# Routed blocks whose second-layer weights come by DMA, final places written with the rows, the weight split moved to the shared stage, and 71 blocks for 72

**Profile.** The page is one execution under the profiler, slowest core; times in us unless marked ns, Lnnn a source line. Parts: engine busy times, 40 slices in busy tenths (PEclk is TensorE's granted clock), DMA queues, the critical chain, the costliest instruction groups (busy, mean ns, idle before and its releaser), DMA issues. The chain is left out here.

```text
span 2723.1 us, 48920 instructions
## 1 busy us (share of the span) xinstructions
PE 2264.5 (83%) x11724; PEld 1830.0 (67%) x11724; DVE 2138.2 (79%) x4622; ACT 1706.0 (63%) x2947; POOL 912.7 (34%) x798
## 2 busy tenths in 40 slices
PE   3997988499999898789999985647777899999970
PEld 2995965377777698577898862225555677777750
DVE  7665964588888887888888889766676699999968
ACT  1552334488888744888888862413433588888865
POOL 0000000377777500000000004047777465666650
PEclk9997999799999999999999976868888899999985
DMA  3000000244445393000000002001111122222219
GB/s 144 0 0 1 0 19 0 83 121 121 121 119 121 95 214 96 0 8 0 1 1 1 0 0 70 0 28 50 51 52 50 47 83 80 78 79 81 83 58 370
DMA packets 139127, 172.05 MB, mean 63 GB/s; under 512 B 16364, under 2 KB 93432, under 8 KB 137912
## 3 DMA queue, kind: packets, MB, share of 16 engines
q1 hardware_dynamic: 117048, 126.70, 16.9%
q0 software_dynamic: 17408, 36.21, 3.9%
q10 hardware_dynamic: 4608, 8.39, 0.8%
HBM read 105.63 MB, written 65.60 MB: 63 GB/s over the span
## 5 line engine op out<-in xcount | busy, mean ns | idle before, releaser
L253 PE MATMUL bank<-t 128*128 128x512 f32 (+1 forms) x2232 | 906.2, 406 | 80.4 <-POOL t L1152 20.8
L255 PE MATMUL bank<-t 128*128 128x512 f32 (+1 forms) x2232 | 865.8, 388 | 0.0
L254 PE MATMUL bank<-t 128*128 128x512 f32 (+1 forms) x2232 | 864.9, 387 | 0.0
L253 PEld LDWEIGHTS bank<-t 128*128 128x128 f32 x2232 | 431.0, 193 | 200.1 <-issue 54.3
L255 PEld LDWEIGHTS bank<-t 128*128 128x128 f32 x2232 | 428.8, 192 | 83.9
L254 PEld LDWEIGHTS bank<-t 128*128 128x128 f32 x2232 | 431.6, 193 | 65.8
L2169 POOL DMA_INDIRECT outs_scratch<-t x288 | 292.8, 1017 | 214.1 <-DMA outs_scratch<-t 109.7
L1564 ACT ACTIVATE t<-bank,t 128x512 f32<-128x512 f32 (+1 forms) x504 | 292.8, 639 | 60.6 <-PE bank L255 39.1
L1934 POOL DMA_INDIRECT rows_scratch<-t x256 | 260.7, 1018 | 186.7 <-DVE t L1971 105.7
L1158 POOL TENSOR_TENSOR t<-t 128x512 fp32r<-128x512 f32 x192 | 261.8, 1370 | 112.6 <-ACT t L1112 112.6
L1152 POOL TENSOR_TENSOR t<-t 128x512 fp32r<-128x512 f32 x32 | 56.4, 1763 | 509.6 <-ACT t L1122 509.6
(11 more groups left out here) (258 smaller groups left out, 3938.9 us busy)
## 6 DMA issues: line engine op xcount, KB each, us to landing
t<-mask_scratch SPq DMA_DIRECT2D x192, 256.0 KB, 3.3
rows_scratch<-t SPq DMA_DIRECT2D x72, 264.0 KB, 5.1
t<-rows_scratch SPq DMA_DIRECT2D x72, 264.0 KB, 2.9
t<-outs_scratch SPq DMA_DIRECT2D x32, 512.0 KB, 10.2
X<-xT_dram SPq DMA_DIRECT2D x8, 1024.0 KB, 14.3
out_dram<-X ACTq DMA_DIRECT2D x32, 256.0 KB, 8.0
t<-ffn_dram SPq DMA_DIRECT2D x9, 512.0 KB, 3.5
outs_scratch<-t POOLq DMA_INDIRECT x288, 2.2
```

The costliest lines, as they stand in the source:

```text
L253: nc.tensor.matmul(dst, w_low, x_high, start=start, stop=False)
L254: nc.tensor.matmul(dst, w_high, x_low, start=False, stop=False)
L255: return nc.tensor.matmul(dst, w_high, x_high, start=False, stop=stop)
```

**Starting point.**

| what | before |
|---|---|
| time, median of 3 | 2723.55 us |
| the profiled execution's own time | 2725.19 us |
| span of its profile | 2723.1 us |
| TensorE busy | 2264.5 us (83%) |
| VectorE busy | 2138.2 us (79%) |
| ScalarE busy | 1706.0 us (63%) |
| GpSimd busy | 912.7 us (34%) |
| mean granted TensorE clock | 0.918 of full speed |
| shared stage, GpSimd's 256 indirect DMAs | issued from 1801.1 to 2141.7 us |
| of that, their mean length, and waits on "issue" | 1018 ns each; 73.3 us in 230 waits |

**Reference program.**

```python
def _L1_ffn_ref(x, Wr, W1s, b1s, W2s, b2s, W1p, b1p, W2p, b2p):
    B, S, D, F, E, K = (8, 1024, 128, 512, 8, 2)      # here x is 128 x 128 x 128
    gelu = lambda t: jax.nn.gelu(t, approximate=False)
    shared = gelu(x @ W1s + b1s) @ W2s + b2s
    rw = jax.nn.softmax(x @ Wr, axis=-1)
    topw, topi = jax.lax.top_k(rw, K)
    topw = topw / jnp.sum(topw, axis=-1, keepdims=True)
    mask = jnp.sum(jax.nn.one_hot(topi, E, dtype=topw.dtype) * topw[..., None], axis=-2)
    h = gelu(jnp.einsum('bsd,edf->bsef', x, W1p) + b1p)
    priv = jnp.einsum('bsef,efd->bsed', h, W2p) + b2p
    routed = jnp.einsum('bsed,bse->bsd', priv, mask)
    return shared + routed

x = x + _L0_gnn_ref(_layernorm(x), ..., adj, ...)
x = x + _L0_ffn_ref(_layernorm(x), ...)
x = x + _L1_gnn_ref(_layernorm(x), adj, ...)
x = x + _L1_ffn_ref(_layernorm(x), ...)
```

**Change tried.**

- The block stage: the second matrix of a block's expert is copied within SBUF by a DMA on SyncE's queue, 512 KB a block and one block ahead; ScalarE copies the first matrix and the two biases as before. Row loads are issued three blocks ahead, behind it.
- Every row in `rows_scratch` carries the final place of its result. So the scatter sends two row tiles (ScalarE copies the second from the first), and VectorE's five small operations on ids a block become one copy, with a second one on GpSimd.
- 71 blocks for 72.
- The private experts' weights are split in the shared stage, in 16 halves, one every second group, by ScalarE (high) and VectorE (low); the shared expert's at the end of the router stage. GpSimd's splitting goes.
- The second router multiplies the turned group from the left, which gives the logits by tokens at once; the product by experts, its copy and its turning back go.
- The first router's turns and products are issued one group earlier. The stage that adds the graph network's result turns Y where it lies, in four banks, unrolled.

```diff
-BLOCKS = 2 * TOKENS // BLOCK + E1
+BLOCKS = (2 * TOKENS + E1 * (BLOCK - 1)) // BLOCK
...
-        outs_dram = nc.dram_tensor("outs_scratch", (2 * TOKENS + SLOTS, D), F32, kind="Internal").ap()
+        outs_dram = nc.dram_tensor("outs_scratch", (2 * TOKENS + 2 * BLOCK, D), F32, kind="Internal").ap()
...
-                    if t.has(4):
-                        g, v = t.group(4)
+                    if t.has(5):
+                        g, v = t.group(5)
...
+                    if t.has(4):
+                        turn(pe, *t.group(4), xn, psT, xn_ready, xnT_ready, t_done)
+                    if t.has(2):
+                        g, v = t.group(2)
...
-        fill = take(NQ, ROW)
+        fill = take(2, NQ, ROW)
...
-                with sp.Fori(0, BLOCKS) as j:
-                    sp.dma_start(rows_dram.rearrange("(n q p) c -> p n q c", p=P, q=NQ)[:, bass.ds(j, 1)],
-                                 fill).then_inc(s_fill, 16)
+                sp.wait_ge(fill_ready, 3)
+                block_rows = rows_dram.rearrange("(n q p) c -> p n q c", p=P, q=NQ)
+                with sp.Fori(0, BLOCKS // 2) as j:
+                    for u in range(2):
+                        sp.dma_start(block_rows[:, bass.ds(j * 2 + u, 1)], fill[:, u:u + 1]).then_inc(s_fill, 16)
+                if BLOCKS % 2:
+                    sp.dma_start(block_rows[:, BLOCKS - 1:BLOCKS], fill[:, 0:1]).then_inc(s_fill, 16)
...
+                for g in range(G):
+                    if g >= 4:
+                        pe.wait_ge(x_ready.sem, x_ready.done(g - 4))
+                    for b in range(NB):
+                        at = (g * NB + b) * P
+                        last = nc.tensor.transpose(psT[g % 4][:, b * P:(b + 1) * P], Y[:, at:at + P], ident)
+                    last.then_inc(t_done, 1)
...
-            @block.gpsimd
-            def _(pool):
-                for e in range(E1 + 1):
-                    part = parts(e)
-                    full = raw[:, e % 2, :].rearrange("p (l c) -> p l c", l=2)
-                    pool.wait_ge(s_raw[e % 2], 16 * (e // 2 + 1))
-                    nc.gpsimd.tensor_copy(part[:, :, 0, :], full).then_inc(high_ready, 1)
-                    pool.wait_ge(high_ready, e + 1)
-                    nc.gpsimd.tensor_tensor(part[:, :, 1, :], full, part[:, :, 0, :].bitcast(F32), ALU.subtract)\
-                        .then_inc(low_ready, 1)
...
+                dve.wait_ge(high_ready, 1)
+                nc.vector.tensor_tensor(shared[:, :, 1, :], shared_raw, shared[:, :, 0, :].bitcast(F32), ALU.subtract)
...
-                    if t.has(3):
-                        g, v = t.group(3)
-                        act.wait_ge(t_done.sem, t_done.done(g))
-                        act.wait_ge(r_done.sem, r_done.done(g - 2))
-                        nc.scalar.copy(xnT[:, v, :], psT[v][:, :]).then_inc(xnT_ready.sem, 1)
                     if t.has(2):
                         g, v = t.group(2)
-                        act.wait_ge(r_done.sem, r_done.done(g))
+                        act.wait_ge(t_done.sem, t_done.done(g))
                         act.wait_ge(l_done.sem, l_done.done(g - 2))
-                        nc.scalar.copy(lT[0:E1, v, :], psR[v][0:E1, :]).then_inc(lT_ready.sem, 1)
+                        nc.scalar.copy(xnT[:, v, :], psT[v][:, :]).then_inc(xnT_ready.sem, 1)
 
                 over_groups(act, body, ahead=4)
+                act.wait_ge(raw_loaded, 16)
...
-                    if t.has(0):
-
-                        g, v = t.group(0)
-                        pe.wait_ge(lT_ready.sem, lT_ready.done(g))
+                    if t.has(1):
+                        g, v = t.group(1)
+                        pe.wait_ge(xnT_ready.sem, xnT_ready.done(g))
                         pe.wait_ge(l_used.sem, l_used.done(g - 2))
-                    if t.has(2):
-
-                        g, v = t.group(2)
-                        pe.wait_ge(xnT_ready.sem, xnT_ready.done(g))
-                        pe.wait_ge(lT_ready.sem, lT_ready.done(g - 2))
-                        nc.tensor.matmul(psR[v][0:E1, :], cst("wr"), xnT[:, v, :], start=True, stop=True)\
-                            .then_inc(r_done.sem, 1)
-                    if t.has(0):
-
-                        g, v = t.group(0)
                         for b in range(NB):
-                            last = nc.tensor.transpose(psL[v][:, b * E1:(b + 1) * E1], lT[0:E1, v, b * P:(b + 1) * P],
-                                                       ident[0:E1, 0:E1])
+                            last = nc.tensor.matmul(psL[v][:, b * E1:(b + 1) * E1], xnT[:, v, b * P:(b + 1) * P],
+                                                    cst("wr"), start=True, stop=True)
...
-        xa = [take(NB, ROW) for _ in range(2)]
+        xa = [[take(NB, ROW) for _ in range(2)] for _ in range(2)]
...
+            @block.sync
+            def _(sp):
+                with sp.Fori(0, 2 * E1) as h:
+                    sp.wait_ge(wlow_ready.sem, wlow_ready.done(h - 1))
+                    sp.dma_start(raw, ffn1[:, 0:E1 * EW].rearrange("p (h c) -> p h c", c=FK * D)[:, bass.ds(h, 1), :])\
+                        .then_inc(raw_loaded, 16)
...
-                                                     xa[v][:, b, :], None).then_inc(scattered[v], 16)
+                                                     xa[v][k][:, b, :], None).then_inc(scattered[v], 16)
...
-                        pool.wait_ge(xa_ready.sem, xa_ready.done(g))
-
+                        pool.wait_ge(ids_ready.sem, ids_ready.done(g))
+                        pool.sem_inc(groups_taken, 1)
+                        pool.wait_ge(xb_ready.sem, xb_ready.done(g))
...
+                def split_low(h):
+                    dve.wait_ge(whigh_ready.sem, whigh_ready.done(h))
+                    nc.vector.tensor_tensor(halves[:, bass.ds(h, 1), 1, :], raw,
+                                            halves[:, bass.ds(h, 1), 0, :].bitcast(F32), ALU.subtract)\
+                        .then_inc(wlow_ready.sem, 1)
 
...
-                    nc.vector.tensor_copy(xa[v][:, :, D:D + 2].bitcast(I32), slot[:, bass.ds(g * NB, NB), 1:3])\
-                        .then_inc(xa_ready.sem, 1)
+                    ids_of = slot[:, bass.ds(g * NB, NB), 2]
+                    nc.vector.tensor_copy(xa[v][0][:, :, D].bitcast(I32), ids_of)
+                    nc.vector.tensor_scalar(xa[v][1][:, :, D].bitcast(I32), ids_of, 1.0, None, ALU.add)\
+                        .then_inc(ids_ready.sem, 1)
...
+                        if k == 3 and t.u == 0 and t.has(0):
+                            split_low(t.it)
...
+                def second_rows(g, v):
+                    act.wait_ge(xa_ready.sem, xa_ready.done(g))
+                    act.wait_ge(rows_sent.sem, rows_sent.done(g - 2))
+                    nc.scalar.copy(xa[v][1][:, :, 0:D], xa[v][0][:, :, 0:D]).then_inc(xb_ready.sem, 1)
+
+                def split_high(h):
+                    act.wait_ge(raw_loaded, h * 16 + 16)
+                    nc.scalar.copy(halves[:, bass.ds(h, 1), 0, :], raw).then_inc(whigh_ready.sem, 1)
...
+                        if k == 3 and t.u == 0 and t.has(0):
+                            split_high(t.it)
+                        if k == 2 and t.has(3):
+                            second_rows(*t.group(3))
...
-                def load(q, u, d=0):
-                    n = q * 2 + u + d
+                def load_rows(q, v):
+                    n, u = q * 2 + v, v % 2
                     sp.wait_ge(t_done.sem, t_done.done(n - 2))
                     sp.wait_ge(ids_kept.sem, ids_kept.done(n - 2))
                     sp.dma_start(xrow[u], rows_dram.rearrange("(n q p) c -> p n q c", p=P, q=NQ)[:, bass.ds(n, 1)])\
                         .then_inc(loaded[u], 16)
 
-                with sp.Fori(0, BLOCKS // 2) as q:
-                    load(q, 0)
-                    load(q, 1)
+                def load_w2(q, v):
+                    n, u = q * 2 + v, v % 2
+                    e = nc.sync.value_load(owner[0:1, bass.ds(n, 1)], min_val=0, max_val=E1 - 1)
+                    sp.wait_ge(down_done.sem, down_done.done(q * (2 * FK) + ((v - 2) * FK + FK - 1)))
+                    sp.dma_start(w2s[u].bitcast(F32), WB[:, bass.ds(e, 1), 2:4, :].bitcast(F32)).then_inc(w2_loaded[u], 16)
+
+                load_w2(0, 0)
+                for n in range(3):
+                    load_rows(0, n)
+                assert (BLOCKS - 3) % 2 == 0
+                with sp.Fori(0, (BLOCKS - 3) // 2) as q:
+                    for u in range(2):
+                        load_w2(q, u + 1)
+                        load_rows(q, u + 3)
+                load_w2(0, BLOCKS - 2)
+                load_w2(0, BLOCKS - 1)
...
+                    pool.wait_ge(ids_kept.sem, ids_kept.done(n))
+                    pool.sem_inc(blocks_taken, 1)
+                    nc.gpsimd.tensor_copy(id_out[u], row_ids[:, bass.ds(n, 1), :]).then_inc(ids_out, 1)
+                    pool.wait_ge(ids_out, n + 1)
```

(146 more changed lines are left out.)

29 lines of the change are left out of this document (10 added, 19 removed).

**Effect.** The edit hardly moved the run time (-0.2%).

The changed kernel took 2718.66 us (median of 12 runs, 2716.64 to 2721.04) against 2723.6 us for the kernel before beside it: a ratio of 0.998, 95% interval 0.9973 to 0.9988. It is faster by 0.2%, some 5 us, where 31 us were forecast. The profiled execution has a span of 2717.3 us.

The account below looks back on a forecast made before the run. It took the block stage as bound by TensorE, the shared stage by GpSimd's DMAs, with the gain in the router stage: -29 + 3 + 3 - 6.6 - 1 = about -31 us, so 2692 us, 8 times in 10 between 2676 and 2712 us.

Parts of the forecast that it names:

- the price of a router group: Second router stage: a group falls from 2.56 us to about 1.6 to 1.7 us, with turns 0.73 and new products 0.85.
- The gain of 29 us: Second router stage: 0.9 us less a group, 29 us over 32 groups.
- VectorE's normalising: Router stage: without GpSimd's subtractions beside it, its average should fall from 544 ns towards 341 ns.
- Splitting the shared expert's weights at the stage's end: End of the router stage: splitting the shared weights there gives 3 us back.
- lightening ScalarE and VectorE: Block stage: TensorE is busy 99.80 of 100 us, so removing their work ends no wait; a block keeps 6.6 us.
- The missing block: Block stage: the one block that falls away is worth 6.6 us.
- The feared form: Block stage: weight copy lands 1 us late in each of 71 blocks, costing 71 us, about 2764 us; any slowdown over 0.2%: 0.07.
- The shared stage was put 3 us longer: Shared stage: 256 indirect DMAs stay, back to back; 3 us added for later first send and VectorE and GpSimd colliding.
- The adding stage: Stage adding the graph network's result: bound by VectorE, gains 1 us.
- The first router, judged to be bound by TensorE: First router: no idle time in its steady state, so issuing earlier gives nothing.

**Why the prediction missed.**

**What set the outcome.** The change is 0.2% faster, 2718.66 us for 2723.6, and not 1.1%, because its new product in the second router runs at half of TensorE's clock. The router's logits used to come from one float32 product of 8 by 512 in two passes and a turning back; the change computes them in four products of two passes each, so in eight small matmuls of 8 columns, each behind a load of 128 by 128 weights. With it TensorE is busy for 37.00 of 37 us at a granted clock of 0.50 (1.2 GHz); over the same stretch of the kernel before, with the old product, it had 1.00 (2.4 GHz). With the old product put back and the rest of the change kept, the clock was 1.00 again from 1670 to 1720 us and the kernel took 2699.47 us, a ratio of 0.9917 (0.99 to 0.9933) to the kernel before. With the new product alone in the kernel before it took 2737.17 us, slower by 0.5% or 13.9 us. So the change without its new product is worth about 23 us. Between that kernel and the changed one lie 17 to 19 us. In the traces 13.8 of them lie in the router stage (64.6 for 78.4 us), as much as the product cost alone. Another 3.7 lie in the block stage, where every second block is late in the changed kernel and none with the old product; why stays open.

**The step that failed: the price of a router group.** The prediction put a group at 1.6 to 1.7 us, from turns of 0.73 us and small products of 0.85 us, both worked out from rows of which the greater part lay at the full clock. It named no clock for this stage, and so took for granted that the new mix of instructions would have the same one. Measured, the turns take 0.89 us and the eight products 1.56 us, 2.45 us in all. The sizes at full clock were right enough: with the wide product computed beside the small ones and unused, the clock went to 1.00 and the two took 0.56 and 0.92 us, 1.48 together; the same group, wide product included, took 4.56 us at half the clock and 2.43 us at the full clock, in one trace. The gain of 29 us became 4.8 us.

**What was right about that stage.** The prediction had seen that VectorE's normalising was slowed by GpSimd's subtractions beside it, and would fall from 544 towards 341 ns: it fell to 342 ns. The timeline of the kernel before shows the hold-up itself: an instruction of 0.34 us took 2.50 us and ended 0.08 us behind the subtraction that ran beside it. That is where the gain comes from once the clock holds: with the old product and no GpSimd work the stage took 64.6 us from its first turned group to its last logits, for 83.2 us before. Part of these 18.6 us is the clock as well, as in windows of 10 us it lay between 0.50 and 0.77 beside GpSimd's work, where TensorE waited, and at 0.83 and then 1.00 without it. Splitting the shared expert's weights at the stage's end was put at 3 us; the stretch behind it grew by 4.6 us.

**Busy time does not tell the clock.** In the router stage an engine busy for 37.00 of 37 us stayed at 0.50, and one busy for 36.17 us had 1.00. In windows of 1 us, where the wide product was added, the clock reads 0.50 up to 1704 us, 0.57 in the one window in which it changes, and 1.00 behind it. The Trainium skill, "TensorE: Matmul & The Clock Gate", Part 1, has the same two states, half and full; it says that the clock gate goes by how busy the engine has lately been, and that "the default state is throttled, and activity releases the throttle". The two states agree with the traces. The busy time of the profile does not stand for that activity here: between these kernels the kind of work differed, not the idle time.

**The block stage.** It was read as bound by TensorE, so that lightening ScalarE and VectorE would bring nothing. That held: with the second matrix copied by ScalarE as before and all else changed, a block took 6.66 us with ScalarE at 89%, as before. The missing block was put at 6.6 us; the stage's sends became 2.6 us shorter. Of the other 4 us about 3 went to a slower pace: with the copy by DMA a block takes 6.70 us on average, for 6.66 before, as every second one is 0.08 us late, and that over 70 blocks. The feared form, a copy that lands later than it is needed, did not come: it lands after 2.9 us, and TensorE shows no wait for it. Why TensorE issues late at the head of each second block stays open. It goes when the DMA copy goes (2713.97 us, ratio 0.9969, 0.9959 to 0.9979), but it was also absent with the DMA copy in place when the old router product was put back, and moving TensorE's code by seven instructions left it as it was.

**The smaller terms.** The shared stage was put 3 us longer, for a later first send and for collisions between VectorE and GpSimd; its sends were 3.3 us shorter, as their mean length fell from 1018 to 1005 ns. Nor do they run back to back, as the prediction read them: of 340.6 us before, 73.3 went to waits on "issue", and 72.9 after. The 3.3 us can't be put down to the change: with the new product alone, which leaves the shared stage as it was, its sends took 338.0 us, and in the other kernels with the changed shared stage 334.6 to 339.4 us. The adding stage and all ahead of it gave 2.1 us where 1 us was forecast; 1.7 of them lie ahead of the stage's first addition. The first router, judged to be bound by TensorE, ran on as before: from 395 to 455 us TensorE was busy for 60.00 of 60 us at 1.00 in both kernels. Between the shared stage's last send and the block stage's first, 2.6 us were lost that the prediction had not looked for.

**The range.** 2676 to 2712 us was too narrow at its upper end: it left 16 to 20 us for errors, and the clock alone was worth 26. A forecast that a TensorE-bound stage gets other instructions should have had a second branch at the other clock: with 32 groups of 2.45 instead of 1.65 us it ends 26 us higher, at 2718 us. That this is so near to the measured 2718.66 us is luck, as the other terms missed by up to 6 us and cancel to within 1 us: the shared stage's by -6.3, the block stage's by +4.0, the unforeseen stretch between them by +2.6, the split's by +1.6 and the adding stage's by -1.1 us.

**What to carry to other kernels.**

Before a product is put in a form with fewer columns for each weight load, ask which clock TensorE has in that stage and what keeps it there; price the new form at 1.2 GHz as well, and look at the granted clock of the stage before anything else in the result. Busy time says nothing of it: a stage can be 100% busy with small loads and run at half speed, and dropping wide float32 work from it can cost what it saved. Taking elementwise work from GpSimd that holds up VectorE in a stage was worth a good deal here (18.6 of 83.2 us, once the clock was kept), while moving a copy from an engine at 89% in a stage bound by another brought nothing, and cost some 3 us.

**What the runs showed of the hardware.**

- With eight-column float32 products, each behind a 128 by 128 weight load, and four turns a group, the granted clock stayed at 0.50 for 75 us with TensorE busy throughout. With two 512-column bfloat16 matmuls a group on top (0.81 of 3.23 us at that clock) it stayed there too. With two 512-column float32 passes on top (0.95 of 2.43 us at the full clock) it rose to 1.00, in the profiled execution only some 45 us into the stage; with the old product alone it rose within some 5 us, between 1663 and 1664 us.
- The clock can pay for added work: with the wide product added to each group, a group took 2.43 us once the clock was up, for 2.45 us at half the clock without it. The whole kernel took 2722.57 us, 4 us more than the changed one.
- Beside a GpSimd subtraction of 128 by 1024 (2343 ns) one VectorE normalising of 128 by 128 took 2.50 us and ended 0.08 us behind it; over the stage the mean rose from 342 to 544 ns.
- A copy of 512 KB within SBUF by DMA landed after 2.9 us (median of 71). The core's DMA traffic in that stage was 157 GB/s for 80, and TensorE showed no wait for the copy.
